# Attention and two deformable 3x3 convolutions: the max products on 64 rows in pairs, three score banks, and the value sums copied out of PSUM by ScalarE

### What is the reference?

```python
# x is (2, 128, 32, 32) f32; 8 heads of 16 channels, 1024 pixels
h = group_norm(x)
q, k, v = heads(qkv_w @ h + qkv_b)
attn = softmax(einsum('bhnd,bhmd->bhnm', q, k) * 16 ** -0.5, axis=-1)
x = x + proj_w @ einsum('bhnm,bhmd->bhnd', attn, v) + proj_b
residual = x
dy1, dx1 = build_offset(conv2d(x, w_tm1, b_tm1), conv2d(x, w_tr1, b_tr1))
out = relu(group_norm(deform_conv(x, dy1, dx1, w_dc1), g1, be1, 32))
dy2, dx2 = build_offset(conv2d(out, w_tm2, b_tm2), conv2d(out, w_tr2, b_tr2))
out = group_norm(deform_conv(out, dy2, dx2, w_dc2), g2, be2, 32)
return relu(out + residual)
```

### What was edited?

The max products take four of the six slots (64 rows), and the two matmuls for the two halves of the keys are issued as a pair: one reads partitions 0 to 63 of the stacks, the other partitions 64 to 127, from copies of q and of the upper keys (the twins, held where the convolutions later have `flat`, `cur` and `wdc_sb`). A max unit is now such a pair, and two are issued for every four scores. Scores take three banks in turn (0, 1, 7), and the value sums one bank (6), which ScalarE copies out after the fifth exponential of the next half step. The loops over groups are unrolled.

The channels of q and k are reordered by the weights (head fastest), so that the parts are stored to DRAM slot by slot and a group's whole stack comes back in one DMA. The high part is taken from PSUM directly. Groups 2 and 3 are stored and loaded after the first maxima have come in; the weights `w_dc` are loaded when the last max product is done, and the last half step waits for them. The bias of the offset convolutions becomes a 9-row bf16 product.

```diff
@@ -51,8 +51,8 @@
 MAXROW = STACK
 UNITS = KT * GROUP
 MAXT = GROUP * QT
-MAX_PACE = (4, 4, 4, 4, 4, 4, 4, 4)
-TAKE_O_AT = 8
+MAX_PACE = (2, 2, 2, 2, 2, 2, 2, 2)
+TAKE_AT = 4
 AHEAD = 6
 PBUF = 8
 PASSES = 2 * BATCH
@@ -73,6 +73,8 @@
 SHARED_ROWS = (None, (9, 15), (17, 23))
 FIRST_BANK, RING = 3, 5
 FAR_M = 32 + TAPS
+SCORE_BANKS = (0, 1, 7)
+O_BANK = 6
 SUMS_BANK = (2, 0)
...
-        parts = carve(4 * 3 * PIX // 2).bitcast(BF16).rearrange("p (u s n) -> p u s n", u=4, s=3)
+        left0 = carve(2 * PIX).rearrange("p (u n) -> p u n", u=2)
+        left = (left0, left1)
+        w_rows = acc0[:, CH:3 * CH]
+        q_twin = (flat[:, :, :].rearrange("p b n -> p (b n)").bitcast(BF16),
+                  cur[:, :, :, :].rearrange("p b h w -> p (b h w)").bitcast(BF16))
+        k_twin = [wdc_sb[:, :, :].rearrange("p l n -> p (l n)").bitcast(BF16)[:, n * GROUP * HALF:(n + 1) * GROUP * HALF]
+                  for n in range(2)]
...
+        def low_part(engine, b, op):
+
+            u = 2 * b + op
+            engine.wait_ge(mid_ready, u + 1)
+            engine.tensor_sub(parts[:, u, 2, :], left[b][:, op, :], parts[:, u, 1, :]).then_inc(low_ready[op], 1)
+
+        def store_rows(engine, g, op, part):
+
+            b = g // 2
+            u = 2 * b + op
+            if part == 0:
+                engine.wait_ge(high_ready, 2 * u + 2)
+            elif part == 1:
+                engine.wait_ge(mid_ready, u + 1)
+            else:
+                engine.wait_ge(low_ready[op], b + 1)
+            half = g % 2 * (CH // 2)
+            for slot, s in enumerate((A_PARTS, B_PARTS)[op]):
+                if s == part:
+                    engine.dma_start((q_rows, k_rows)[op][g, slot], parts[half:half + CH // 2, u, part, :]
+                                     ).then_inc(rows_out[op][g], STEP)
+
+        def load_stack(engine, g, op):
+
+            engine.wait_ge(rows_out[op][g], len(A_PARTS) * STEP)
+            engine.dma_start((q_stack, k_stack)[op][0:STACK, g * GROUP * PIX:(g + 1) * GROUP * PIX],
+                             (q_rows, k_rows)[op][g].rearrange("s (d h) n -> (s d) (h n)", h=GROUP)
+                             ).then_inc(stacks_in[op][g], STEP)
+
+        def stack_up(engine, g, op):
+
+            for part in range(3):
+                store_rows(engine, g, op, part)
+            load_stack(engine, g, op)
+
+        def load_twins(engine, g):
+
+            for op in range(2):
+                engine.wait_ge(rows_out[op][g], len(A_PARTS) * STEP)
+            engine.dma_start(q_twin[g % 2][64:128, 0:GROUP * PIX], q_rows[g, 0:4].rearrange("s (d h) n -> (s d) (h n)", h=GROUP)
+                             ).then_inc(twins_in[g], STEP)
+            engine.dma_start(k_twin[g % 2][64:128, :].rearrange("p (h n) -> p h n", h=GROUP),
+                             k_rows[g, 0:4].rearrange("s (d h) n -> (s d) h n", h=GROUP)[:, :, HALF:PIX]
+                             ).then_inc(twins_in[g], STEP)
         def wait_stacks(engine, g):
...
@@ -409,12 +430,17 @@
         @block.sync
         def _(sp):
             sp.dma_start(x1[:, 0:PIX], x[0]).then_inc(x_in, STEP)
-            sp.dma_start(cst_sb[:, :], cst).then_inc(cst_in, STEP)
-            sp.dma_start(prm_sb[:, :], prm).then_inc(prm_in, STEP)
+            sp.dma_start(gmat, cst[:, 0:128]).then_inc(gmat_in, STEP)
+            sp.dma_start(prm_sb[:, 256:640], prm[:, 256:640]).then_inc(wv_in, STEP)
+            sp.wait_ge(bias_out, 2 * STEP)
+            sp.dma_start(qkb_sb[:, :], qk_bias).then_inc(bias_in, STEP)
             sp.wait_ge(consts_set, 4)
             sp.dma_start(k_stack[MAXROW:MAXROW + 2, :].rearrange("s (h n) -> s h n", n=PIX),
                          ones2[:, :].unsqueeze(1).to_broadcast([2, GROUPS * GROUP, PIX])).then_inc(ones_in, STEP)
             stack_up(sp, 0, 0)
+            load_twins(sp, 0)
+            stack_up(sp, 1, 0)
+            load_twins(sp, 1)
             def max_to_rows(s):
@@ -434,13 +460,20 @@
                 max_to_rows(g * 2 + half)
                 rows_to_stack(g * 2 + half, g, half)
-            step_rows(0, 0)
-            for g in range(1, GROUPS):
-                wait_stacks(sp, g)
-            with sp.Fori(0, GROUPS - 1) as g:
-                step_rows(g, 1)
-                step_rows(g + 1, 0)
-            step_rows(GROUPS - 1, 1)
+            for s in range(2 * GROUPS):
+                if s == 2:
+                    wait_stacks(sp, 2)
+                if s == 3:
+                    wait_stacks(sp, 3)
+                step_rows(s // 2, s % 2)
+                if s in (1, 3):
+                    sp.wait_ge(max_scores, (s + 1) * MAXT)
+                    load_twins(sp, s // 2 + 2)
+            sp.wait_ge(max_scores, 2 * GROUPS * MAXT)
+            wdc_slots = wdc_sb[:, :, :].rearrange("p l (k n) -> p l k n", k=TAPS)
+            wdc_taps = w_dc.rearrange("p l (k n) -> p l k n", k=TAPS)
+            sp.dma_start(wdc_slots[:, :, 1:TAPS, :], wdc_taps[:, :, 0:TAPS - 1, :]).then_inc(wdc_in, STEP)
+            sp.dma_start(wdc_slots[:, :, 0:1, :], wdc_taps[:, :, TAPS - 1:TAPS, :]).then_inc(wdc_in, STEP)
             for b in range(BATCH):
                 sp.wait_ge(relu_done, b + 1)
                 sp.dma_start(out[b], accs[b]).then_inc(out_done, STEP)
...
@@ -478,8 +521,16 @@
                 e = HD if g else 2 * HD
                 nc.gpsimd.tensor_copy(v_grp[:, :, :, 0:e], v_all[:, g // 2, :, h0:h0 + GROUP, 0:e]).then_inc(vgrp_ready, 1)
                 if g == 0:
-                    stack_up(pool, 1, 0)
-                    nc.gpsimd.memset(cur[:, :, :, :], 0.0).then_inc(border_set, 1)
+                    pool.wait_ge(max_in, STEP)
+                    for late in (2, 3):
+                        for op in range(2):
+                            stack_up(pool, late, op)
+                    pool.dma_start(cst_sb[:, 128:], cst[:, 128:]).then_inc(cst_in, STEP)
+                    pool.dma_start(woff_sb[:, :, :, :], w_off).then_inc(conv_in, STEP)
+                    for part in range(3):
+                        pool.dma_start(cbias_sb[3 * part:3 * part + 3, :], c_bias).then_inc(grid_in, STEP)
+                        pool.dma_start(grid_sb[3 * part:3 * part + 3, :], grid).then_inc(grid_in, STEP)
+                    pool.dma_start(coef_sb[:, :].bitcast(U16), coef).then_inc(coef_in, STEP)
...
+            nc.gpsimd.tensor_copy(grid9[:, :], grid_sb[:, :]).then_inc(coefs_ready, 1)
+            is_part = place[0:9, 18:20]
+            for n in range(2):
+                link(nc.gpsimd.tensor_scalar(is_part[:, n:n + 1], neg_qx[0:9, :], -2.5 - 3 * n, None, ALU.is_lt))
+            link(nc.gpsimd.tensor_copy(bias_left[:, :], cbias_sb[:, :]))
+            for n in range(2):
+                link(nc.gpsimd.tensor_copy(bias_hi[:, :], bias_left[:, :]))
+                link(nc.gpsimd.tensor_scalar(bias_sub[:, :], bias_hi[:, :], is_part[:, n:n + 1], None, ALU.mult))
+                link(nc.gpsimd.tensor_tensor(bias_left[:, :], bias_left[:, :], bias_sub[:, :], ALU.subtract))
+            nc.gpsimd.tensor_copy(bias9[:, :], bias_left[:, :]).then_inc(coefs_ready, 1)
...
                     nc.gpsimd.tensor_copy(tiled(flat[:, b, :], c), col_tile(image, c)).then_inc(flat_ready, 1)
+            pool.wait_ge(max_scores, 2 * GROUPS * MAXT)
+            nc.gpsimd.memset(cur[:, :, :, :], 0.0).then_inc(border_set, 1)
             pool.wait_ge(border_set, 1)
             pool.wait_ge(x1_ready, 2)
             tile_pixels(0, as_image(x1[:, 0:PIX]))
@@ -530,15 +594,8 @@
...
@@ -546,32 +603,45 @@
             gn_sqrt(0, BATCH)
-            act.wait_ge(prm_in, STEP)
-            for b in range(BATCH):
+            act.wait_ge(bias_in, STEP)
+
+            def high_parts(b):
+
                 for op in range(2):
                     for half in range(2):
                         n = 4 * b + 2 * op + half
                         act.wait_ge(qk_mm, n + 1)
-                        nc.scalar.activation(whole[:, 2 * b + op, half * HALF:(half + 1) * HALF], ps[:, n % 4, :],
-                                             ACT.Identity, bias=qk_b[:, op:op + 1]).then_inc(whole_ready, 1)
-
-            for b in range(BATCH):
-                stack_up(act, b, 1)
-
-
-            act.sem_inc(probs_ready, 2)
+                        nc.scalar.activation(parts[:, 2 * b + op, 0, half * HALF:(half + 1) * HALF], ps[:, n % 4, :],
+                                             ACT.Identity, bias=qk_b[:, op:op + 1]).then_inc(high_ready, 1)
+
+            high_parts(0)
+            store_rows(act, 0, 1, 0)
+            high_parts(1)
+            store_rows(act, 0, 1, 1)
+            store_rows(act, 0, 1, 2)
+            load_stack(act, 0, 1)
+            stack_up(act, 1, 1)
+
+
+            act.sem_inc(probs_ready, len(SCORE_BANKS))
             act.sem_inc(probs_used, PBUF)
-            for b in range(BATCH):
-                for op in range(2):
-                    for s in range(3):
-                        act.wait_ge(parts_out[b][op][s], STEP)
```

(142 more changed lines are left out.)

83 lines of the change are left out of this document (25 added, 58 removed).

### What did one profiled run look like?

One profiled execution on the slowest core, in us unless ns is written; L12 is line 12 of the kernel. 1 busy time (PEld: TensorE's weight loads), 2 busy tenths in 40 slices (PEclk: granted clock), 3 DMA queues, 4 the chain that ended last, 5 costly groups with the idle time before them and its releaser, 6 DMA issues.

```text
span 531.7 us, 8838 instructions
## 1 busy us (share of the span) xinstructions
PE 449.0 (84%) x3046; PEld 189.7 (36%) x3046; DVE 347.3 (65%) x480; ACT 235.5 (44%) x455; POOL 48.9 (9%) x82
## 2 busy tenths in 40 slices
PE   0734838999999999999889776998999899988991
PEld 0320102222222222222122223555655565556771
DVE  6654955887788787886133666466857674767743
ACT  1400005666767766776733264128133812281211
POOL 4094400000000000021001022000010001000000
PEclk9985557999999999999999995999999989999996
DMA  8299970000000000000000000000000000000101
GB/s 289 73 182 190 179 96 1 2 1 2 0 1 0 1 0 1 0 1 2 1 1 0 2 0 1 1 2 1 1 1 2 1 1 1 1 2 2 41 1 44
DMA packets 8481, 15.04 MB, mean 28 GB/s; under 512 B 2763, under 2 KB 3083, under 8 KB 8446
## 3 DMA queue, kind: packets, MB, share of 16 engines
q10 hardware_dynamic: 3772, 7.32, 7.0%
q1 hardware_dynamic: 3762, 4.81, 3.8%
q0 software_dynamic: 912, 2.43, 2.5%
HBM read 10.23 MB, written 4.26 MB: 27 GB/s over the span
## 4 chain that ended last, share of the span: by engine, by line
PE 74%; DVE 10%; ACT 6%; DMA 6%; issue 3%; ACTq 0%; SPq 0%; DVEq 0%
PE ps L1253 14%; PE ps L1076 13%; PE ps L1087 11%; PE ps L1176 11%; PE ps L1068 9%; PE ps L1161 4%; DVE mx L724 4%; DMA k_parts<-arena 3%; ACT arena L598 2%; DMA max_rows<-mxT 2%; PE ps L1049 2%; PE ps L1184 2%; ACT arena L572 2%; PE ps L1142 2%; PE ps L1193 1%
## 5 line engine op out<-in xcount | busy, mean ns | idle before, releaser
L724 DVE TENSOR_REDUCE mx<-ps 128x1 f32<-128x1024 f32 x128 | 152.8, 1222 | 49.7 <-PE ps L1068 48.5
L572 ACT ACTIVATE arena<-ps 128x512 f32<-128x512 f32 x256 | 139.1, 595 | 82.8 <-PE ps L1076 80.8
L1068 PE MATMUL ps<-arena 96*128 (+1 forms) x256 | 104.6, 427 | 14.4 <-DMA arena<-k_parts 10.7
L1076 PE MATMUL ps<-arena 98*128 (+1 forms) x256 | 98.5, 392 | 19.7 <-DMA arena<-max_rows 9.0
L1253 PE MATMUL ps<-arena 128*128 128x140 f32 (+9 forms) x576 | 80.6, 295 | 6.7 <-DVE arena L909 6.7
L588 ACT COPY arena<-ps 128x512 f32<-128x512 f32 x32 | 18.7, 585 | 127.6 <-PE ps L1176 127.6
L1253 PEld LDWEIGHTS ps<-arena 128*128 128x128 f32 x576 | 69.9, 196 | 13.8 <-DVE arena L909 8.1
L1076 PEld LDWEIGHTS ps<-arena 98*128 (+1 forms) x256 | 24.1, 97 | 123.2 <-ACT arena L572 59.7
L1087 PE MATMUL ps<-arena 128*32 128x512 f32 x512 | 67.4, 604 | 0.0
L1176 PE MATMUL ps<-wdc_sb,flat 128*32 128x256 f32 x1024 | 64.2, 392 | 0.0
L1176 PEld LDWEIGHTS ps<-wdc_sb,flat 128*32 128x32 f32 x1024 | 30.7, 112 | 27.7 <-issue 11.0
(11 more groups left out here) (121 smaller groups left out, 303.0 us busy)
## 6 DMA issues: line engine op xcount, KB each, us to landing
arena<-k_parts ACTq DMA_DIRECT2D x24, 128.0 KB, 8.9
arena<-q_parts SPq DMA_DIRECT2D x12, 128.0 KB, 4.6
k_parts<-arena ACTq DMA_DIRECT2D x6, 256.0 KB, 7.8
arena<-q_parts POOLq DMA_DIRECT2D x12, 128.0 KB, 9.8
wdc_sb<-in_w_dc ACTq DMA_DIRECT2D x1, 1024.0 KB
q_parts<-arena SPq DMA_DIRECT2D x3, 256.0 KB, 2.1
q_parts<-arena POOLq DMA_DIRECT2D x3, 256.0 KB, 4.5
coef_sb<-in_coef ACTq DMA_DIRECT2D x1, 578.2 KB, 7.3
```

The source lines that it names most:

```text
L572: nc.scalar.activation(probs[:, u % PBUF, :], ps[:, u % 2, :], ACT.Exp, scale=float(HD) ** -0.5).then_inc(probs_ready, 1)
L724: nc.vector.reduce_max(mx[:, i:i + 1], ps[:, buf:buf + 2, :], AX.XY).then_inc(max_taken, 1)
L1068: last = nc.tensor.matmul(ps[:, 2 + 2 * (i % 2) + keys, :], q_stack[0:STACK, head_cols(g, j, qt * 128, 128)], k_stack[0:STACK, head_cols(g ...
L1076: nc.tensor.matmul(ps[:, u % 2, :], k_stack[0:STACK + 2, head_cols(g, j, kt * 128, 128)], q_stack[0:STACK + 2, head_cols(g, j, half * HALF ...
```

### How fast was the old version?

| | before |
|---|---|
| time, median of 3 runs | 532.43 us (529.42 to 533.49) |
| the profiled execution: time, span | 533.47 us, 531.7 us |
| busy: PE, DVE, ACT, POOL | 449.0, 347.3, 235.5, 48.9 us |
| mean granted TensorE clock | 0.927 of full speed |
| DMA moved | 15.04 MB |
| first max matmul, first score matmul starts | 45.93 us, 81.12 us |

### Did it help?

The kernel now needs 5.6% less time.

The changed kernel takes 501.72 us (median of 4 runs, 500.45 to 502.59) against 531.14 us for the kernel before on the same chip; the ratio is 0.9441 with a 95% interval of 0.9393 to 0.9489. It is faster by 29.4 us. The spans of the two profiled executions are 531.7 and 500.7 us, 31.0 us apart.

A forecast was written before the change was run, and what follows sets the result against it. With three engines at 2.4 to 2.5 us per round, VectorE's reductions were to bound attention. Savings of 31 + 5 + 13 + 2 less 14 made 37 us, giving 495 us, 478 to 512 in 8 of 10 cases.

The forecast's parts named there:

- the third bank for scores: Attention: a third score bank hides the wait for the exponential while TensorE does value products.
- the wait for the exponential: Attention before the change: a 0.43 us wait in each round of four units, taken from the profile rows.
- what a pair costs TensorE: Attention round: matmuls start 0.22 us apart, pairs overlap; scores and pairs 0.9 + 0.5 us, value products 1.0, together 2.4 us.
- VectorE's two reductions: Attention round: two tiles at 1.223 us, 2.45 us, bound the stage; 2.6 us per round assumed, 31 us off over 53 rounds.
- the plain ones without: Attention: the 11 rounds without max products lose the wait for the exponential and give 5 us.
- the first transfer of maxima: Front: with groups 2 and 3 held back it takes about 3 us instead of 10.94, 8 us off.
- an earlier start: Front: contiguous stacks bring the first max product some 5 us earlier, even with the twins.
- What was given back: Losses set against the gains: short rounds at half steps, second transfer and late weights, 14 us in the sum.
- The second transfer of maxima: Attention: it meets the late stacks, costing 3 us.
- The wait for the convolution weights ahead of the last half step: End of attention: 1 MB of weights issued only after the last maxima costs about 5 us.
- The 1 us at each of six half steps: Attention: max rows have only about three short rounds ahead of their half step, about 1 us lost at each of six boundaries.
- The bias product: Offset convolutions: the cheaper bias product gives 2 us.

### Why was the prediction right, and where its terms were off?

The prediction said 495 us, 478 to 512; the kernel takes 501.7 us against 531.1 us before.

**Where the time went, kernel by kernel.** The times are medians; the other columns are of one profiled execution each. All rows behind the second are the changed kernel with the difference named. The front ends with the first score product, attention with the first product of the convolutions. A round is four units of attention: four scores, two max units (a pair each, in the kernel before two matmuls over 96 rows) and four value products. All figures are in us.

| kernel | time | front | attention | convolutions | round with max products |
|---|---|---|---|---|---|
| before | 531.1 | 81.1 | 205.1 | 245.4 | 3.10 to 3.19 |
| changed | 501.7 | 67.4 | 191.8 | 241.6 | 2.72 |
| with two score banks | 530.6 | 66.2 | 219.7 | 243.5 | 3.21 |
| pairing undone, twins loaded | 510.7 | 67.1 | 196.6 | 245.2 | 2.83 |
| pairing undone, no twins | 507.0 | 63.9 | 196.2 | 245.2 | 2.83 |
| the two pairs of a round in a row | 512.6 | 66.0 | 203.2 | 241.5 | 2.93 |
| groups 2 and 3 not held back | 501.0 | 70.3 | 186.1 | 245.5 | 2.72 |
| wait for the convolution weights later | 496.6 | 65.9 | 186.9 | 243.0 | 2.72 |

The convolutions are the same code in all rows but the first, and still vary by 4 us; so do the fronts by over 1 us where nothing in them was changed. Differences of that size in these columns are not explained here.

**The main cause is the third bank for scores.** The prediction said that it hides TensorE's wait for the exponential, and it does: with two score banks and all else as changed, the kernel takes 530.6 us, 28.9 us more, a ratio to the kernel before of 0.9957 instead of 0.9441. With two banks TensorE can only write a score when the exponential before the last one is done, and in a round of four units it waits 0.49 us for that (3.21 against 2.72 us). The rounds without max products show the same without any pair in them: 2.88 us with two banks, in the kernel before and in that run, and 2.40 us with three. There the fourth score still waits, as ScalarE's four exponentials of 0.60 us fill the round. The gain of this bank depends on what TensorE has in between: with the two pairs of a round moved behind its four scores, three banks were again too few, the fourth score waited 0.43 us, and the kernel took 512.6 us.

The parts of the change do not add up one by one. With two score banks the front keeps its gain (66.2 us), but attention takes 219.7 us, 14.6 us longer than in the kernel before: a round with pairs is then no shorter than one without them (3.21 against 3.10 to 3.19 us), and the wait for the convolution weights and the start at half clock are still paid. The third bank takes 27.9 us off that. Added to the kernel before alone, it was not tried; the round of the kernel with the pairing undone, 2.83 us, gives an estimate of 3.16 - 2.83 = 0.33 us per round there.

**A row misread.** The prediction took the wait for the exponential as 0.43 us ahead of the value products. That row is the idle time of the weight loader. The value products start 0.31 us behind the matmul before them in the kernel before and 0.32 us in the changed one, so nothing was waited for there. In the kernel before the wait is about 0.33 us, ahead of the third and fourth scores. The remedy was the right one all the same, since it is the free bank that these scores wait for.

**The step that failed: what a pair costs TensorE.** The prediction took 0.22 us for each matmul and 2.4 us of TensorE in a round, let VectorE's two reductions bound it, and put 2.6 us. Measured is 2.72 us, and TensorE has no idle time in it. The two products of a pair do overlap, they start together. But each change between 98-row scores and 64-row pairs, and from a pair to the value products, adds about 0.1 us to the 0.215 us between like matmuls: four such steps per round, some 0.4 us, where the kernel without pairs has one. With the pairing undone and the twins kept the kernel took 510.7 us with a round of 2.83 us. So the pairing, which takes two matmuls of 0.215 us out of the way, is worth only 0.11 us per round. Two pairs in a row followed each other at 0.22 us, which shows that the cost goes with the change of form and not with the pair. The Trainium skill, TensorEngine Tiling (Array Packing), section Key Properties, says that changing the tiling mode drains TensorE, while changing only the tile does not; the 0.1 us per change and its absence between two pairs agree with it. These runs do not tell a drain from a weight load (0.09 to 0.10 us for each) that can't be hidden. Over the 53 rounds with max products, 3.16 us on average before and 2.73 us after, the gain is 53 x 0.43 = 23 us, not 31; the plain ones without gave 0.48 us each, as forecast.

**The twins have a price at the front.** They are the copies of q and of the upper keys that the second product of a pair reads, and the first max product waits for them. Without pairs and without twins it starts 3 us earlier, and the kernel took 507.0 us instead of 510.7 us. Pairs and twins together are then worth about 5 us of time (507.0 against 501.7 us; the intervals of the two ratios, 0.9477 to 0.9584 and 0.9393 to 0.9489, overlap slightly). In the traces only 1.0 us of this lies ahead of the convolutions, whose first product starts at 260.1 and 259.1 us; the rest is in the convolutions, which the pairs do not touch. So the runs show that pairs and twins together gain little, and not how much.

**The front was right in its sum and not in its parts.** Forecast were 13 us: 8 from the first transfer of maxima and 5 from an earlier start. Measured are 13.8 us: the first max product starts 3.2 us earlier and the way from it to the first score is 10.6 us shorter. It was put down to groups 2 and 3 being held back. Without holding them back, the first score starts only 2.9 us later, the transfer takes 5.05 us where it was 10.94, and the kernel takes 501.0 us, the same. So most of the shorter transfer comes from something else in the new order of loads, none of whose parts (one DMA per stack, the late constants) was tried by itself.

**What was given back.** Forecast were 14 us in three parts. The second transfer of maxima meets the late stacks as forecast: forecast 3 us, and TensorE stands still for 4.2 us there. The wait for the convolution weights ahead of the last half step: forecast 5 us, the gap is 3.93 us, and with the wait moved behind that half step the kernel took 496.6 us, 5.1 us less. That is more than the gap: TensorE also works at half clock for nearly 7 us behind it (0.53 of full speed over 230 to 237 us), and with the wait moved the last half step runs at full clock. The 1 us at each of six half steps never came: apart from the second and the last, each half step begins without waiting for its maxima, and the starts of these half steps are 21.8 us apart on average, 8 x 2.72.

Not forecast at all was the clock. The granted clock is at half (1.2 GHz) while TensorE waits for VectorE's first 16 reductions, and the earlier start of attention lies in that stretch: TensorE works at half clock from 67.35 to 76 us, and for 3.4 us more after the wait at 91 to 96 us. The first two half steps take 52.8 us instead of 2 x 21.8 = 43.6 us: 4.2 us of the 9.2 us are the wait, and the other 5 us are put down to the clock. The run that did not hold groups 2 and 3 back has no such wait; its first two half steps take 46.5 us with the clock at half until 77.8 us, so about 3 us of loss are left there. No run isolates the clock.

**The bias product** was forecast at 2 us. Two sets of offset products, one behind the other, take 7.34 us before and 6.02 us after, and four such blocks make 5.3 us. The stage as a whole is 3.9 us shorter, but as the same code takes 241.5 to 245.5 us in the other rows of the table, this total is not resolved.

So the sum of 37 us came out at 31 us in the trace: the front gave 13.8 us for 13, the convolutions 3.9 us for 2, and attention 13.3 us for 22. In attention the rounds gave 8 us too little, and what was given back was as large as forecast, but made of other parts: 6 us of waits never came, and in their place stand the half clock and a longer second transfer: 9.2 us in the first two half steps and 5.1 us at the last make 14 us. That the total lies near the forecast owes something to these errors going both ways.

### What carries over to other kernels?

When an engine in the middle of a chain alternates with a slower-answering one, look in its timeline for the wait at the alternation before cutting its work: one more buffer was worth 28.9 us here, and taking a quarter of the score-sized matmuls out of TensorE's way by pairing was worth 0.11 us per round, about 5 us of attention, most of which the loads of the twins cost again; with two score banks the pairs shortened no round at all. Find the wait in the starts of the matmuls, not in the idle time of the weight loader, which shows 0.43 us where nothing waited. Count a packed matmul by the distance between starts in its real neighbourhood, not by its own overlap: each change of form costs, and moving the packed ones together can cost more than it gives if they were hiding another wait. A load issued late is best waited for right ahead of its first reader: that gave 5.1 us here.

### What did the runs show of the hardware that was not expected?

- A change between a matmul over 98 rows and a pair over 2 x 64 rows, in either direction, and from a pair to 128 x 32 value products, added about 0.1 us to the 0.215 us between starts (0.31 to 0.32 us). Between two pairs it was absent (0.22 us), and between 96-row and 98-row matmuls too (0.215 us).
- Two matmuls on rows 0 to 63 and 64 to 127 started together (128.31 and 128.31 us), and each took 0.39 us, as one alone does.
- Work that starts earlier may start at the lower clock: here the first 9 us of attention ran at 1.2 GHz instead of the first 5 us before. Behind the two waits of TensorE in attention, 4.2 and 3.9 us long, it ran at 1.2 GHz for another 3.4 us and nearly 7 us.
- Most transfers of maxima (2 or 8 KB) landed 1.3 to 1.4 us after their issue; amid the loads of the stacks the one on the chain took 10.94 us in the kernel before and 5.05 us in the changed kernel without the hold.
